# Gates of the second head half transposed in 64-row groups, with a new order of the last layer's work

### Which function is being tuned?

```python
m = embs @ map_w.T + map_b
n = sem / norm                      # sem: m in 8 heads of 32
cos_adj = (cos(n, n) * ~mask > THRESHOLD)
q, k = m @ q_w.T + q_b, m @ k_w.T + k_b            # 8 heads of 32
p_attn = softmax(where(mask, NEG, q @ k.T / sqrt(32))) * keep
adj = cos_adj * p_attn                             # the "gates"
Ax = adj @ (embs @ gcn_map_w.T + gcn_map_b)        # per head
out = relu(Ax @ gcn_W.T / (adj.sum(-1) + 1))
x = layernorm(x + out)
```

### What does the change do?

Half 1's gates are now transposed like half 0's, in pieces of 64 rows, after all gates of the half are ready; the pieces go to banks 0 and 3, ordered by graph. VectorE empties bank 0 and ScalarE bank 3, each graph by graph. The keys' products of the next step move between the two halves of the weighted values, and wait themselves for the split input. On TensorE the transposes of the half's first heads move behind the input's transposes and the other stream's pair products. The queues of ScalarE and VectorE are reordered as shown.

```diff
@@ -142,9 +142,9 @@
 
         RG = 2
         probs = [probs_all[:, s].rearrange("p (b h j) -> p b h j", b=GB, h=H) for s in range(STREAMS)]
-        gates_t = [[probs_t_all[:, s, half].rearrange("p (b h i) -> p b h i", b=GB, h=H) for half in range(2)]
+        gates_t = [[probs_t_all[:, s, half].rearrange("p (g i) -> p g i", i=N) for half in range(2)]
                    for s in range(STREAMS)]
-        probs_t = [gates_t[s][0] for s in range(STREAMS)]
+        probs_t = [probs_t_all[:, s, 0].rearrange("p (r h i) -> p r h i", r=GB, h=H) for s in range(STREAMS)]
 
         flat = {name: [v[s][:].rearrange("p c n -> p (c n)") for s in range(STREAMS)]
                 for name, v in (("m", m_rows), ("sq", square), ("q", qt), ("k", kt))}
@@ -156,7 +156,7 @@
         HP = P // 2
 
         def gate_column(half, p, i):
-            return (i % GB) * 2 + i // GB if (half, p) == (1, 1) else i
+            return (i % GB) * 4 + p * 2 + i // GB if half == 1 else p * 4 + i
 
         def halves(flat_ap):
             return flat_ap.rearrange("p (g a i) -> p a g i", a=2, i=HP)
@@ -649,6 +649,8 @@
                 project_t(s, 0, WMQ, g_part).then_inc(q_psum[s], 1)
 
             def graph_project_k(t, s):
+                pe.wait_ge(xt_hi_ready[s], ATTN_ITS + t + FULL)
+                pe.wait_ge(xt_lo_ready[s], ATTN_ITS + t + FULL)
                 project_t(s, 1, WMK, g_part).then_inc(k_psum[s], 1)
 
             def square_sums(t, s):
@@ -668,7 +670,7 @@
                     emptied = (q_ready[s], ATTN_ITS + t), (k_ready[s], ATTN_ITS + t), (inv_norm_ready[s], t), \
                         (v_ready[s], ATTN_ITS + t)
                 else:
-                    emptied = (gt_ready[0][s], t * 2), (gt_ready[1][s], t * 3), None, None
+                    emptied = (gt_ready[0][s], t * 3), (gt_ready[1][s], t * 3), None, None
                 for r in (range(4) if half == 0 else (2, 3, 0, 1)):
                     if emptied[r] is not None:
                         pe.wait_ge(emptied[r][0], emptied[r][1] + FULL)
@@ -686,34 +688,31 @@
 
             def transpose_gates(t, s, half, p):
 
-                pe.wait_ge(gate_ready[p][s], t * 2 + half + FULL)
-                if half == 0:
-                    pe.sem_inc(probs_seen[s], 1)
-                    for i in range(4):
-                        last = [transpose_half(s, 0, p * 4 + i, probs[s][:, p, i, :], a) for a in range(2)]
-                    if p == 1:
-                        for a in range(2):
-                            last[a].then_inc(gt_psum[a][s], 1)
-                    return
+                for b in range(GB if half == 1 else 1):
+                    pe.wait_ge(gate_ready[p if half == 0 else b][s], t * 2 + half + FULL)
+                pe.sem_inc(probs_seen[s], 1)
                 for i in range(4):
-                    o = gate_column(half, p, i) * N
-                    last = pe.transpose(psum[s][:, GT_BANK[half][p], o:o + N], probs[s][:, p, i, :], ident[:])
-                last.then_inc(gt_psum[p][s], 1)
+                    last = [transpose_half(s, GT_BANK[half][a] - a, gate_column(half, p, i), probs[s][:, p, i, :], a)
+                            for a in range(2)]
+                if p == 1:
+                    for a in range(2):
+                        last[a].then_inc(gt_psum[a][s], 1)
 
             def gated_values(t, s, half):
 
-                pe.wait_ge(gt_ready[0][s], t * 2 + half + FULL)
-                pe.wait_ge(gt_ready[1][s], t * 3 + half + FULL)
+                for a in range(2):
+                    pe.wait_ge(gt_ready[a][s], t * 3 + half + FULL)
                 pe.wait_ge(v_ready[s], ATTN_ITS + t + FULL)
                 for b in range(GB):
                     if half == 1 and b == 1:
-                        pe.wait_ge(gt_ready[1][s], t * 3 + 2 + FULL)
+                        for a in range(2):
+                            pe.wait_ge(gt_ready[a][s], t * 3 + 2 + FULL)
                     for r in range(4):
                         p, q = divmod(r, 2)
                         v = b * D + (4 * half + r) * DK
                         o = (half * GB + b) * N
                         last = pe.matmul(psum[s][r * DK:(r + 1) * DK, 2, o:o + N], v_rows[s][:, v:v + DK],
-                                         gates_t[s][half][:, p, gate_column(half, p, q * GB + b), :], start=True, stop=True)
+                                         gates_t[s][half][:, gate_column(half, p, q * GB + b)], start=True, stop=True)
                 if half == 1:
                     last.then_inc(g_out_psum[s], 1)
 
@@ -727,23 +726,23 @@
 
             def graph(now, nxt, led=False):
                 for s, other, ending in ((0, 1, now), (1, 0, nxt)):
-                    if now is not None:
-                        transpose_gates(now, s, 1, 0)
                     if nxt is not None:
                         if not (led and s == 0):
                             graph_transpose_x(nxt, s)
                     if ending is not None:
                         graph_pairs(ending, other, 0)
                     if now is not None:
+                        transpose_gates(now, s, 1, 0)
                         transpose_gates(now, s, 1, 1)
                         gated_values(now, s, 0)
+                    if nxt is not None:
+                        graph_project_k(nxt, s)
+                    if now is not None:
                         gated_values(now, s, 1)
                     if nxt is not None:
                         graph_project_m(nxt, s)
                     if now is not None:
                         transpose_out(now, s)
-                    if nxt is not None:
-                        graph_project_k(nxt, s)
                     if ending is not None:
                         transpose_gates(ending, other, 0, 0)
                         transpose_gates(ending, other, 0, 1)
@@ -934,9 +933,9 @@
                        .then_inc(gt_ready[1][s], 1)
                 else:
                     for b in range(GB):
-                        act.activation(gates_t[s][1][:, 1, b * 2:b * 2 + 2].rearrange("p r i -> p (r i)"),
-                                       psum[s][:, GT_BANK[1][1], b * 2 * N:(b + 1) * 2 * N], ACT.Copy) \
-                           .then_inc(gt_ready[1][s], 1)
+                        act.activation(halves(probs_t_all[:, s, 1])[:, 1, b * 4:(b + 1) * 4],
+                                       psum[s][:, GT_BANK[1][1], b * GB * N:(b + 1) * GB * N].rearrange("p (g i) -> p g i", i=HP),
+                                       ACT.Copy).then_inc(gt_ready[1][s], 1)
 
             def out_copy(t, s):
                 act.wait_ge(g_out_psum[s], t + FULL)
@@ -952,26 +951,25 @@
                         graph_q(ending, other)
                     if now is not None:
                         graph_exps(now, s, 1, 1)
+                    if nxt is not None:
+                        if not (led and s == 0):
+                            split_hi(ATTN_ITS + nxt, s, 1)
                     if summed is not None:
                         rstd_of(ATTN_ITS + summed, other)
-                    if nxt is not None:
-                        if not (led and s == 0):
-                            split_hi(ATTN_ITS + nxt, s, 1)
                     if now is not None:
                         gt1(now, s, 1)
                     if ending is not None:
                         graph_exps(ending, other, 0, 0)
+                        graph_exps(ending, other, 0, 1)
                     if now is not None:
                         out_copy(now, s)
-                    if ending is not None:
-                        graph_exps(ending, other, 0, 1)
                     if nxt is not None:
                         m_square(nxt, s)
+                        graph_k(nxt, s)
+                    if ending is not None:
+                        gt1(ending, other, 0)
+                    if nxt is not None:
                         m_out(nxt, s)
-                    if ending is not None:
-                        gt1(ending, other, 0)
-                    if nxt is not None:
-                        graph_k(nxt, s)
                         inverse_norms(nxt, s)
 
             act.preload_act_table_set("natural_log_exp_and_others")
@@ -1173,8 +1171,10 @@
                     dve.tensor_copy(halves(probs_t_all[:, s, 0])[:, 0], psum[s][:, 0, :].rearrange("p (g i) -> p g i", i=HP)) \
                        .then_inc(gt_ready[0][s], 1)
                 else:
-                    dve.tensor_copy(gates_t[s][1][:, 0].rearrange("p r i -> p (r i)"), psum[s][:, 0, :]) \
-                       .then_inc(gt_ready[0][s], 1)
+                    for b in range(GB):
+                        dve.tensor_copy(halves(probs_t_all[:, s, 1])[:, 0, b * 4:(b + 1) * 4],
+                                        psum[s][:, GT_BANK[1][0], b * GB * N:(b + 1) * GB * N].rearrange("p (g i) -> p g i", i=HP)) \
+                           .then_inc(gt_ready[0][s], 1)
 
             def output_scale(t, s):
 
```

(24 more changed lines are left out.)

### Where does the old version spend its time?

The page is one execution under the profiler, slowest core; times in us unless marked ns, Lnnn a source line. Parts: engine busy times, 40 slices in busy tenths (PEclk is TensorE's granted clock), DMA queues, the critical chain, the costliest instruction groups (busy, mean ns, idle before and its releaser), DMA issues. The chain is left out here.

```text
span 2637.9 us, 93390 instructions
## 1 busy us (share of the span) xinstructions
PE 2603.5 (99%) x31916; PEld 2371.5 (90%) x31916; DVE 2083.0 (79%) x6042; ACT 2106.9 (80%) x7749; POOL 1031.6 (39%) x1549
## 2 busy tenths in 40 slices
PE   8999999999999999999999999999999999999997
PEld 8999999999999999999999999888888888888886
DVE  6777787887777777788777777778888888888886
ACT  6777777777777777777777777788888888888886
POOL 3444545454444444554545444412212212222222
PEclk9999999999999999999999999999999999999998
DMA  2222222222222212222122222112122122121121
GB/s 83 67 60 68 59 68 59 68 62 80 63 64 62 68 59 68 59 82 68 61 66 63 64 63 64 59 56 62 50 62 62 50 62 59 53 62 58 54 62 41
DMA packets 231552, 164.70 MB, mean 62 GB/s; under 512 B 79328, under 2 KB 231520, under 8 KB 231520
## 3 DMA queue, kind: packets, MB, share of 16 engines
q1 hardware_dynamic: 231520, 164.31, 21.2%
HBM read 97.14 MB, written 67.11 MB: 62 GB/s over the span
## 5 line engine op out<-in xcount | busy, mean ns | idle before, releaser
L833 ACT ACTIVATE probs_all<-probs_all,neg_max 128x128 f32<-128x128 f32 x1536 | 596.1, 389 | 12.9 <-DVE neg_max L1042 2.4
L383 POOL TENSOR_TENSOR probs_all<-probs_all,rcp 128x512 f32<-128x512 f32 x192 | 199.7, 1040 | 705.8 <-DVE rcp L1048 705.8
L924 ACT ACTIVATE probs_all<-psum,neg_max 128x128 f32<-128x128 f32 x1024 | 366.6, 393 | 60.4 <-DVE neg_max L1155 60.4
L1056 DVE COPY probs_t_all<-psum 128x512 f32<-128x512 f32 x192 | 132.9, 692 | 258.9 <-PE psum L521 258.7
L407 POOL TENSOR_SCALAR x_new<-y_sum,neg_mean,rstd 128x256 f32<-128x256 f32 x512 | 282.6, 559 | 137.4 <-ACT rstd L856 127.0
L489 PE MATMUL psum<-xt_hi,w_hi 128*128 128x256 f32 x1536 | 331.3, 297 | 2.1 <-DVE xt_lo L1027 2.1
L847 ACT ACTIVATE ot_hi<-psum 128x512 fp32r<-128x512 f32 x192 | 114.8, 598 | 263.8 <-PE psum L583 263.8
L489 PE MATMUL psum<-xt_hi,w_lo 128*128 128x256 f32 x1536 | 309.3, 283 | 0.0
L489 PE MATMUL psum<-xt_lo,w_hi 128*128 128x256 f32 x1536 | 308.7, 283 | 0.0
L1165 DVE SCALAR_TENSOR_TENSOR probs_all<-psum,probs_all 128x128 f32<-128x128 f32 x1024 | 246.7, 288 | 71.3 <-ACT probs_all L924 71.2
L833 ACT ACTIVATION_READ_ACCUMULATOR probs_all<-probs_all,neg_max 128x1 f32 x1536 | 287.5, 187 | 0.0
(11 more groups left out here) (115 smaller groups left out, 7197.1 us busy)
## 6 DMA issues: line engine op xcount, KB each, us to landing
x_mid<-x_new SPq DMA_DIRECT2D x192, 256.0 KB, 2.1
stage<-x_mid SPq DMA_DIRECT2D x192, 256.0 KB, 2.7
stage<-in_x SPq DMA_DIRECT2D x64, 256.0 KB, 2.7
x_keep<-x_mid SPq DMA_DIRECT2D x64, 256.0 KB, 3.0
out<-x_new SPq DMA_DIRECT2D x64, 256.0 KB, 2.1
mask_words<-in_adj SPq DMA_DIRECT2D x256, 32.0 KB, 2.3
raw_w<-in_attn_w SPq DMA_DIRECT2D x2, 1024.0 KB, 6.4
raw_w<-in_attn_w SPq DMA_DIRECT2D x2, 512.0 KB, 4.3
```

What stands on the lines that cost most here:

```text
L383: pool.tensor_tensor(probs[s][:, 0], probs[s][:, 0], rcp[s][:, 0:H].unsqueeze(2).to_broadcast([P, H, N]), ALU.mult).then_inc(probs_ready[0 ...
L833: last = act.activation(probs[s][:, b, h, :], probs[s][:, b, h, :], ACT.Exp, bias=neg_max[s][:, b * H + h:b * H + h + 1], accum_out=row_su ...
L924: last = act.activation(probs[s][:, p, i, :], psum[s][:, 2 * p + q, b * N:(b + 1) * N], ACT.Exp, bias=neg_max[s][:, p * 4 + i:p * 4 + i + ...
```

### How long did it take before?

| what | before |
|---|---|
| time, median of 3 runs (lowest, highest) | 2639.55 us (2638.81, 2641.72) |
| profiled execution: its time, its span | 2639.69 us, 2637.9 us |
| from 2000 to 2500 us, inside the last layer: TensorE busy | 498.18 us |
| the same stretch: VectorE busy | 408.17 us |
| the same stretch: ScalarE busy | 438.00 us |
| the same stretch: GpSimd busy | 109.08 us |
| TensorE's granted clock in that stretch | 1.00 |

### Did it help?

New time over old: 1.0037, so close to no change.

The changed kernel takes 2648.68 us (median of 7 runs, 2646.65 to 2653.29) against 2639.55 us: a ratio of 1.0037, 95% interval 1.0027 to 1.0046. It is 9.1 us slower, or 0.14 us in each of the 64 half-steps. From 0 to 1700 us, before the last layer, both kernels show TensorE 1687.39 us busy; the first sums of squares of the last layer load at 1713.63 us before and 1714.08 us after, the last at 2604.48 and 2613.08 us. So nearly all of the difference arises in the last layer.

The account below looks back on a forecast made before the run. The prediction took a ring through TensorE, VectorE and ScalarE to bound the last layer, with no engine full. A half-0 eviction 0.4 us sooner in 64 half-steps gave 26 us less: 2614 us, between 2596 and 2638 us.

Parts of the forecast that it names:

- No engine is simply full; the loop is a ring through three engines: Last layer: pair products (TensorE), maxima (VectorE), exponentials (ScalarE), then gates, transposes, evictions set the 14.2 us half-step, no engine being full.
- The 26 us: Last layer: the half-0 eviction ends 0.1 to 0.6 us sooner, taken as 0.4 us in each of 64 half-steps.
- The products of M and the half-0 transposes fall about 0.5 us sooner relative to the exponentials: TensorE in the last layer: with the output copy, these come about 0.5 us sooner, though square and keys precede the half-0 eviction.
- The transposes' 0.2 us per half-step: TensorE: eight matrices transposed in 64-row pieces go from 0.84 to about 0.6 us, saving 0.2 us per half-step.
- Keys cover the eviction: TensorE: the keys' products, moved between the two groups of weighted values, cover the eviction there; no size given.
- Half-1 transposes 0.1 to 0.3 us sooner: TensorE: half 1's transposes end 0.1 to 0.3 us earlier, although eight now follow the last gate.
- the 0.83 us of the forecast: ScalarE's wait for the half-1 transposes in every half-step before the change, taken as 28.9/35 = 0.83 us.
- The way to slower that was named: VectorE's half-0 eviction queues behind the output rows; if 0.2 us later, 13 us more, 2652 us; slower had chance 0.14.

### Why was the prediction wrong?

**What slowed the kernel.** TensorE's queue sets the period of the last layer, and the change saved 0.33 us of it per half-step in the transposes and lost 0.32 us in a new wait. The keys' products used to stand between the output transposes and the next half's gate transposes and covered VectorE's reading of the output rows. Moved between the weighted values, they leave only the 0.64 us of gate transposes there, and the sums of squares wait for the bank that the output rows still occupy. With the sums in another bank, and the order of every queue as in the changed kernel, the wait is gone and the kernel takes 2630.40 us, 17.6 us less than a version with the wait on the same chip (2647.97 us); the same edit to the kernel before, where the keys cover the output rows, gains nothing (2639.74 against 2638.23 us). With the keys' products put back, and the evictions' order to suit, the kernel takes 2639.96 us and the wait is gone as well.

**What makes it slower rather than equal.** The weighted values, the products of M, the keys and the output transposes take 4.82 us per half-step where they took 4.71 us. In the kernel before, the values paused 0.27 us in their middle for ScalarE's evictions; the keys between them take that wait away, yet the values' sections are about as long as before (1.15 against 1.17 us); the products of M are 0.10 us shorter (1.43 against 1.53 us). The trace has a pause where the weight loads change shape: 0.20 us from the values' 128x32 loads to full 128x128 ones, which now comes twice, 0.13 us from the keys' products to the values, 0.17 us from the output transposes to 64-row pieces, and none from the products of M to the output transposes, both full. The output transposes, followed by 64-row pieces instead of the keys' full loads, have a section of 0.63 us instead of 0.39 us, and 0.43 us when the keys' products are put back behind them. The Trainium skill states in "TensorEngine Tiling (Array Packing)", section Tiling Modes, that changing the tiling mode drains TensorE. This trace agrees so far as there is a pause at each of these changes; it does not show what the pause is. No run took these pauses away alone, so this share is read from the sections of the trace and not isolated.

**"No engine is simply full; the loop is a ring through three engines": the step that failed.** TensorE's queue was all but full. Before the change its loads waited for another engine only about 0.5 us in a half-step of 14.19 us; the rest is its own loads, products and pauses. Taking away its one new wait (the sums in another bank) shortened the period by that wait's whole length (0.33 us), and eight whole transposes in place of the pieces lengthened it by their own excess (0.37 us). Taking time from ScalarE's path alone did nothing: with ScalarE emptying the half-0 gates 0.35 us sooner relative to the sums, the pair products came no sooner (their later mask loads 0.97 us after the sums' loads, 0.96 us in the changed kernel and in the kernel before), and the kernel took 2647.97 us. A late ScalarE does cost: with that same edit and the sums in another bank together, the queries' products waited 0.35 us for ScalarE's Ln, and the kernel took 2642.91 us instead of 2630.40 us.

**The 26 us: a half-0 eviction 0.4 us sooner, 64 times, worth nothing.** The forecast read the eviction's end at 2207.89 and the start of the pair products at 2208.58 as one link of the ring. But the first mask load of those pairs was under way at 2207.63, before the eviction ended, and the pause behind the sums is the same 0.96 us whenever the eviction ends. Nor did the eviction end 0.1 to 0.6 us sooner: counted from the first exponential of half 1, VectorE's part ends 0.15 us sooner and ScalarE's 0.17 us later than before. And with ScalarE's part moved ahead of the keys, the two end 0.15 and 0.18 us sooner than before, yet the kernel takes 2647.97 us. So the wait before the sums is why the kernel is slower, and this term is why even without that wait (2630.40 us) the forecast's 2614 us is not reached.

**"The products of M and the half-0 transposes fall about 0.5 us sooner relative to the exponentials": wrong.** The half-0 transposes start 9.78 us after half 1's first exponential instead of 9.96 us, but 4.15 us after half 0's first exponential instead of 4.06 us, and 7.65 us instead of 7.47 us after the input transposes. The output transposes, right behind the products of M, start 1.2 us later than before, counted from half 1's first exponential, for the keys now stand ahead of them. The forecast followed the exponentials and let TensorE keep up, though its order held more work and pauses than that allowed; and it had not asked who reads the bank of the sums and what stood in front of them until then.

**The transposes' 0.2 us per half-step: right in kind, too small.** As whole matrices at the same places they bring the kernel to 2673.48 us; the pieces are worth 0.37 us per half-step, 24 us.

**Keys cover the eviction: right.** With the keys back behind the output transposes the values' sections are 0.41 us longer, by their wait for the eviction (1.56 against 1.15 us). So the move traded that wait for one of 0.32 us before the sums and for 0.20 us more in the output transposes' section.

**Half-1 transposes 0.1 to 0.3 us sooner: right.** From the start of the queries' products to the first load of the weighted values behind those transposes it is 5.95 us after and 6.24 us before. But ScalarE's shorter wait there (it was 28.9/36 = 0.80 us, not the 0.83 us of the forecast, and became 18.9/35 = 0.54 us) was no gain, since TensorE needed the time anyway.

**The way to slower that was named, VectorE's half-0 eviction behind the output rows: the wrong place.** That eviction queued behind the output rows in the kernel before as well. The output rows did become the trouble, but through the sums of squares, which need their bank, and not through that eviction.

### What carries over to other kernels?

Before believing in a ring through several engines, split each engine's period into sections and count how much of it is waiting for another engine: where almost nothing is, what shortens that queue counts. Look also at pauses that no releaser is named for: some end just after another engine's work does. When work moves in such a queue, ask of its old place what it covered there: here a reader on another engine had to be done with a bank before the next product. A bank that is free anyway can be worth more than a better order, but only where a wait exists.

### What did the runs show of the hardware?

Eight whole 128x128 fp32 transposes took 1.02 us of TensorE's queue, the pause behind them included, and the same eight as sixteen pieces of 64 rows, the two halves into different banks, 0.65 us. A change of the weights' shape left 0.07 to 0.20 us without loads, by the pair of shapes: 0.20 us from 128x32 to 128x128, 0.17 us from full transposes to 128x32 or to 64-row pieces, 0.13 us from the keys' products to either, and 0.07 us from 64-row pieces to 128x32 or 128x128. Behind the sums' product of 512 columns the second mask load came 0.96 to 0.97 us after the sums' first load, with or without waits elsewhere.
